# Value products of two attention layers with 34 or 18 moving columns in place of 64

**Profiler page.** How to read it: one execution, slowest core, us unless ns; L and a number is a source line. 1 busy time by engine, 2 the same in 40 slices (tenths; PEclk the granted TensorE clock), 3 DMA queues, 4 the chain that set the end, 5 groups by cost and what they waited for, 6 DMA issues and landing times.

```text
span 168.7 us, 3572 instructions; the slowest of 8 cores (165.9 to 168.7 us)
## 1 busy us (share of the span) xinstructions
PE 111.9 (66%) x1188; PEld 95.4 (57%) x1188; DVE 93.4 (55%) x191; ACT 54.9 (33%) x90; POOL 52.1 (31%) x61
## 2 busy tenths in 40 slices
PE   0099918008987775616154059868899999999950
PEld 0088915005655564515153047757779999999940
DVE  0007898257366978677399064545455554366352
ACT  0414330016127634411652072334441623123300
POOL 5600620069501645540308700001100445035302
PEclk9999996755599998765555555899999999999995
DMA  5794556674118776001302300000000000001001
GB/s 131 187 290 88 161 131 174 166 198 163 50 21 313 243 249 184 0 12 52 93 0 66 97 0 4 0 8 0 4 2 6 0 0 4 0 0 35 31 2 62
DMA packets 8834, 13.61 MB, mean 81 GB/s; under 512 B 1300, under 2 KB 7060, under 8 KB 8804
## 3 DMA queue, kind: packets, MB, share of 16 engines
q1 hardware_dynamic: 8592, 12.82, 25.3%
q0 software_dynamic: 224, 0.56, 2.0%
HBM read 10.67 MB, written 2.65 MB: 79 GB/s over the span
## 4 chain that ended last, share of the span: by engine, by line
PE 42%; DMA 20%; DVE 14%; issue 11%; ACT 4%; SPq 4%; POOL 2%; DVEq 1%; POOLq 0%; ACTq 0%
DMA cos_sin<-cos_sin_table 5%; PE pv L1146 5%; DMA x_split_parts<-q 4%; DMA q_rows<-x_split_parts 4%; PE chain L1031 4%; DMA s_split_parts<-k 3%; PE chain L1033 3%; PE chain L1032 3%; PE max_scores L1100 3%; DVE q L769 3%; DMA probs<-in_s_wq 3%; PE max_scores L1031 2%; PE scores L1033 2%; PE scores L1031 2%; PE max_scores L1033 2%
## 5 line engine op out<-in xcount | busy, mean ns | idle before, releaser
L490 POOL TENSOR_TENSOR rstd<-rstd,minus_half 128x1 f32<-128x1 f32 x12 | 6.7, 557 | 60.0 <-DVE rstd L832 57.0
L602 ACT ACTIVATE probs<-scores 128x512 f32<-128x512 f32 x24 | 14.1, 596 | 16.5 <-PE scores L1128 16.2
L1146 PE MATMUL pv<-values,probs 128*64 128x64 f32 x384 | 17.6, 241 | 1.3 <-ACT probs L602 1.3
L1146 PEld LDWEIGHTS pv<-values,probs 128*64 128x64 f32 x384 | 15.2, 151 | 3.6 <-issue 3.0
L777 DVE TENSOR_REDUCE maxima<-max_scores 128x8 f32<-128x512 f32 x18 | 11.9, 686 | 7.2 <-PE max_scores L1100 7.2
L496 POOL TENSOR_TENSOR self_w_then_hidden<-s_k,self_w_then_hidden 128x512 fp32r<-128x512 f32 x7 | 9.0, 1290 | 13.1 <-ACT self_w_then_hidden L641 13.1
L473 POOL TENSOR_TENSOR rot<-rot,cos_sin 128x512 f32<-128x512 f32 x4 | 5.6, 1394 | 20.9 <-DMA cos_sin<-cos_sin_table 13.0
L1039 PE MATMUL chain<-q,probs 128*128 128x256 f32 x16 | 5.5, 506 | 8.1 <-ACT probs L645 8.1
L1128 PE MATMUL scores<-q,x_k 97*64 97x256 f16 x64 | 7.4, 320 | 4.6 <-DMA q<-maxima_t 4.6
L769 DVE TENSOR_SCALAR q<-q_rows,small_inputs 96x2048 f16<-96x2048 f16 x10 | 7.1, 762 | 5.9 <-DMA q_rows<-x_split_parts 4.8
L1100 PE MATMUL max_scores<-x_k,q 96*128 96x64 f16 x96 | 5.9, 232 | 6.5 <-DVE q L769 6.5
(11 more groups left out here) (168 smaller groups left out, 353.7 us busy)
## 6 DMA issues: line engine op xcount, KB each, us to landing
probs<-in_late_w SPq DMA_DIRECT2D x2, 512.0 KB, 9.3
q<-in_f_wg SPq DMA_DIRECT2D x1, 1024.0 KB, 5.0
q<-in_f_wu SPq DMA_DIRECT2D x1, 1024.0 KB, 9.2
probs<-in_f_wd SPq DMA_DIRECT2D x2, 512.0 KB, 5.4
q<-in_x_T SPq DMA_DIRECT2D x2, 256.0 KB, 5.5
s_split_parts<-q SPq DMA_DIRECT2D x4, 128.0 KB
s_split_parts<-k SPq DMA_DIRECT2D x4, 128.0 KB
q_rows<-s_split_parts SPq DMA_DIRECT2D x2, 256.0 KB, 3.7
```

The lines of the kernel that those rows point to most:

```text
L602: nc.scalar.activation(PT[pr][:, bass.ts(x, 512)], psX[k % 2][:], ACT.Exp).then_inc(L.exp, 1)
L1146: last = nc.tensor.matmul(psO[pr][(h % 2) * SEQ:(h % 2 + 1) * SEQ, col:col + VW], PT[pr][:, bass.ts(h, SEQ)], vb(L, t)[:, pr, h * L.VS:h * ...
```

**Starting point.**

| what | value |
|---|---|
| time, median of 2 runs | 172.32 us (170.42 to 174.22) |
| the profiled execution's own time | 170.24 us |
| its span on the slowest core | 168.7 us |
| TensorE matmul / weight load busy | 111.9 us (66%) / 95.4 us (57%) |
| VectorE / ScalarE / GpSimd busy | 93.4 us (55%) / 54.9 us (33%) / 52.1 us (31%) |
| products of probabilities and values: matmul busy / on the chain | 17.6 us / 5.0% of the span |

**Task.**

```python
x = layernorm(x + self_attn(x))          # 16 heads of 16, causal, ALiBi bias
x = layernorm(x + cross_attn(x, ctx))    # 32 heads of 8, axial rotary on q and k
x = layernorm(x + ffn(x))                # silu(x @ wg.T) * (x @ wu.T) @ wd.T, hidden 1024
# in both attentions, per sequence and head:
probs = softmax(q @ k.T * scale + bias)  # 64 x 64
out = probs @ v                          # 64 x 16 or 64 x 8
```

**Modification.** Each product reads the head's own `VS` columns of values and writes as many columns of PSUM. Before, it read 64, which run into the next heads' values, and wrote 64, of which the columns past `VS` were overwritten by later heads or never read. Instructions, weights and waits are the same in number.

```diff
@@ attend(L, t, k)
             for h in range(8 * x, 8 * x + 8):
                 col = h // 2 * L.OW
-                last = nc.tensor.matmul(psO[pr][(h % 2) * SEQ:(h % 2 + 1) * SEQ, col:col + VW],
-                                        PT[pr][:, bass.ts(h, SEQ)], vb(L, t)[:, pr, h * L.VS:h * L.VS + VW],
+                last = nc.tensor.matmul(psO[pr][(h % 2) * SEQ:(h % 2 + 1) * SEQ, col:col + L.VS],
+                                        PT[pr][:, bass.ts(h, SEQ)], vb(L, t)[:, pr, h * L.VS:(h + 1) * L.VS],
                                         start=True, stop=True, skip_group_check=True)
```

**After the run.** The kernel now needs 5.8% more time.

The changed kernel takes 180.91 us in the median (180.6 to 183.36, 11 runs), against 171.51 us for the kernel before in the same comparison (170.16 to 174.22, 10 runs). The ratio is 1.0577, with a 95% interval from 1.052 to 1.0633: it is slower by 5 to 6%. In some executions the cores of one die show a lower clock than the others and take longer; the medians here are over all executions and the ratios over the others alone, so a ratio is not the quotient of its two medians. The profiled execution took 181.32 us.

The account below looks back on a forecast made before the run. The products' pace was taken as mostly weight loading and issuing, on 8.4 us of the chain. Savings of 1.4 and 0.4 us, about half taken back, left 0.9 net from about 171: 170.2 us, range 166.8 to 173.2.

Parts of the forecast that it names:

- The sum that gave 170.2 us: Whole kernel: about 171 us before the change, less 0.9 us net saved on the attention products, predicted as 170.2 us.
- The pace falls to about 45 ns at the half clock and 34 at the full one: Attention products: time per instruction falls from 66 and 38 ns, saving 1.4 us at half clock and 0.4 at full.
- net gain of 0.9 us: Attention stages: what remains of the products' savings after exponentials and maxima running beside them take back about half.
- Its clock rises later than at about 107 us: Cross attention: fewer columns delay TensorE's clock, 108.5 to 126 us partly at half; about 176 us, slower by over 2%: 0.12.

**Why the prediction was wrong.**

**The main cause.** The change takes columns out of the products, and with them TensorE loses its full clock; the loss of 9.4 us (180.91 against 171.51 us) is in the main work that runs at 1.2 GHz in place of 2.4. The sum that gave 170.2 us kept the clock as it was before, with a part of the products at the half clock and the rest at the full one, and added nothing for losing it. This is the step that failed, and it outweighs all others. With 18 columns in the cross attention the granted clock was 0.50 on all eight cores from 113 to 126 us, where it had been 0.87 to 1.00. With the head's own 18 columns moved three times over, from the same data and in as many instructions, it was 0.87 to 1.00 again, and the kernel took 174.27 us against 173.01 before. With only every second head narrow it took 172.93 against 172.81.

**Where the loss lies.** In separate runs, narrow products in the cross attention alone gave 178.40 us against 172.81 (ratio 1.0363), in the self attention alone 173.30 (1.0072). Together that is less than the whole ratio of 1.0577, and no run shows what the two do to each other. On the slowest core of the changed kernel 7.1 of 11.0 us were lost in the cross attention, 2.5 us ahead of its second tile, and 1.5 us in the feed-forward step, which now begins at the half clock and gets the full one at about 140 us.

**"The pace falls to about 45 ns at the half clock and 34 at the full one": this step failed.** This is the second step, the smaller one. The prediction read the traces as showing that the pace is mostly one of loading weights and issuing, but still gave the columns about a third of it at the half clock. Their share is far smaller: 16 instructions took 1.05 us with 64 columns and 0.98 with 18 at the half clock (66 and 61 ns). At the full clock a group took 0.66 us with 34 columns and 0.65 and 0.68 in the two groups with 18 that met it, within the 0.64 to 0.69 us with 64. The net gain of 0.9 us that was forecast did not show. The f16 score products, which load other weights and move 64 columns at 61 ns, were a hint: the narrow products came down to just that pace. The Trainium skill, page "TensorE: Matmul & The Clock Gate", section "Back-to-back issue gap", puts the spacing of single matmuls at the full clock at about 60 cycles for any width from 1 to 64 columns. The trace agrees that width makes no difference there, but with a weight load for each matmul 0.66 us for 16 is 41 ns, 99 cycles of 2.4 GHz.

**"Its clock rises later than at about 107 us", about 176 us, as the strongest way to the other side: the mechanism was in the main right, its chance and its size were not.** This rival, that with fewer columns moved the clock rises later, stood inside a chance of 0.12 for slower and outside the range. On no core did the clock rise later in that stretch; up to 126 us it did not rise at all. The estimate also had only the stretch from 108.5 to 126 us partly at the half clock. It lacked the self attention, where the clock also stayed down on some cores, and the first microseconds of the feed-forward step.

**What made the chance too small.** The prediction gives no reason for a chance as small as 0.12. The profile's busy time was no guide to it: with the cross attention alone narrow TensorE was busy 13.00 of 13 us, and the clock was 0.50. The Trainium skill, page "TensorE: Matmul & The Clock Gate", section "What's actually happening", says that the clock is set by how busy the engine has been. By the profile's busy time the trace does not agree, since full busy time went with either level: 13.00 of 13 us at 0.50, and 14.00 of 14 us at 1.00 in the feed-forward step of the changed kernel (155 to 169 us). The kernel before had given a hint: on its slowest core TensorE worked in the cross attention from 99.94 us on without a break and had its full clock only at about 107 us.

**What stays open.** That the number of columns that the products move decides the clock of this stage is shown; whether it is the columns read or those written is not, since every run changed both. Why bf16 matmuls added to the narrow products do not replace the columns is open too: short ones, long ones in a block and long ones spread gave 188.76, 186.33 and 189.38 us, with the clock at 0.50.

**What to carry to other kernels.**

Before taking columns out of small matmuls, compare their spacing with that of a neighbour of another width: where it is nearly the same, cutting columns saves next to nothing (here 66 ns with 64 columns became 61 with 18). Then look at the granted clock of that stretch and at when it rose: columns that cost almost no time can be what brings TensorE to 2.4 GHz, and here they were worth 5 to 6% of the kernel. A stretch in which TensorE is busy throughout and the clock stays at 0.50 is the sign.

**What the runs showed of the hardware that was not expected.**

- TensorE can be busy without a gap for 13 us by the profile and be granted 0.50 all the time (18 columns per product, cores 0 to 3 of the changed kernel); with 54 columns in as many instructions it was granted 0.87 to 1.00.
- A clock raised by 12 matmuls of 128x512 bf16 in an idle stretch (0.83 from 100 to 104 us on the slowest core) was lost there before the narrow products began, and they did not bring it back.
- The two attentions did not pass their clock on: a self attention at 0.50 did not keep the cross attention from 1.00, and a self attention at 1.00 did not help the cross attention with narrow products. In between, from 86 to 100 us, every core of the kernels before and after shows 0.50.
- Removing the extra columns of every second head cost nothing (ratio 1.0012), removing all 5.8%: the effect is not proportional.
